# A fused cross-attention and expert kernel: context high parts stand in front of the exponential, the mask is made in two halves between copies, tokens get a second buffer

**Profiler page.** One profiled execution on the slowest core, in us unless ns is written; L12 is line 12 of the kernel. 1 busy time (PEld: TensorE's weight loads), 2 busy tenths in 40 slices (PEclk: granted clock), 3 DMA queues, 4 the chain that ended last, 5 costly groups with the idle time before them and its releaser, 6 DMA issues. The chain is left out here.

```text
span 1410.6 us, 23671 instructions
## 1 busy us (share of the span) xinstructions
PE 1269.9 (90%) x8625; PEld 1175.0 (83%) x8625; DVE 952.8 (68%) x2408; ACT 711.1 (50%) x1271; POOL 562.6 (40%) x532
## 2 busy tenths in 40 slices
PE   5899999999899999899998999998299999999996
PEld 4788888888889888898888988897188999998996
DVE  3566767667676677666767677756368777777774
ACT  4565665656655656556666566554023433333331
POOL 3142443443434443443434435334214543463342
PEclk8999999999999999999999999999599999999998
DMA  5856625345253344434444344431313212321200
GB/s 167 278 184 186 227 85 194 128 127 202 88 194 129 127 160 133 167 109 170 145 150 167 104 171 140 137 133 42 109 47 116 90 57 94 112 102 50 94 31 12
DMA packets 96706, 181.90 MB, mean 129 GB/s; under 512 B 8624, under 2 KB 76566, under 8 KB 96464
## 3 DMA queue, kind: packets, MB, share of 16 engines
q1 hardware_dynamic: 90448, 166.31, 35.5%
q0 software_dynamic: 6144, 14.09, 2.7%
HBM read 149.38 MB, written 33.82 MB: 130 GB/s over the span
## 5 line engine op out<-in xcount | busy, mean ns | idle before, releaser
L883 PE MATMUL outp<-ctx_hi,probsT_hi 128*128 128x256 f32 (+1 forms) x832 | 244.2, 294 | 0.0
L885 PE MATMUL outp<-ctx_hi,probsT_lo 128*128 128x256 f32 (+1 forms) x832 | 234.1, 281 | 0.0
L884 PE MATMUL outp<-ctx_lo,probsT_hi 128*128 128x256 f32 (+1 forms) x832 | 233.3, 280 | 0.0
L514 ACT ACTIVATE probsT_hi<-turn 128x512 fp32r<-128x512 f32 (+1 forms) x256 | 132.3, 517 | 183.1 <-PE turn L937 181.7
L883 PE MATMUL scores<-ctxT_hi,qkT_hi 128*128 128x402 f32 x512 | 204.7, 400 | 3.6 <-DVE rowmax L724 2.0
L643 DVE TENSOR_TENSOR probsT_lo<-turn,probsT_hi 128x512 fp32r<-128x512 f32 (+1 forms) x256 | 150.6, 588 | 80.0 <-ACT probsT_hi L514 74.8
L1198 ACT ACTIVATE hid_hi<-hid 128x512 fp32r<-128x512 f32 x128 | 80.9, 632 | 242.2 <-DVE hid L1246 242.2
L572 ACT ACTIVATE probs<-probs,negmax 128x1608 f32<-128x1608 f32 x64 | 105.0, 1641 | 161.0 <-DVE negmax L734 161.0
L885 PE MATMUL scores<-ctxT_hi,qkT_lo 128*128 128x402 f32 x512 | 181.9, 355 | 0.0
L884 PE MATMUL scores<-ctxT_lo,qkT_hi 128*128 128x402 f32 x512 | 181.9, 355 | 0.0
L883 PEld LDWEIGHTS outp<-ctx_hi,probsT_hi 128*128 128x128 f32 (+1 forms) x832 | 157.0, 189 | 2.8
(11 more groups left out here) (159 smaller groups left out, 3254.8 us busy)
## 6 DMA issues: line engine op xcount, KB each, us to landing
mask_in<-in_mask_BxSxS_ik SPq DMA_DIRECT2D x64, 800.5 KB, 4.8
ctxT_lo_raw<-in_ctx_1024T SPq DMA_DIRECT2D x32, 804.0 KB, 7.6
room<-in_L_ffn_w SPq DMA_DIRECT2D x16, 1024.0 KB, 5.7
ctx_lo_raw<-in_ctx SPq DMA_DIRECT2D x16, 896.0 KB, 7.3
ctx_lo_raw<-in_ctx SPq DMA_DIRECT2D x16, 640.0 KB
slots<-blank SPq DMA_DIRECT2D x8, 1040.0 KB, 10.8
rows<-slots SPq DMA_DIRECT2D x16, 520.0 KB, 3.5
room<-in_x SPq DMA_DIRECT2D x16, 512.0 KB, 4.8
```

What stands on the lines that cost most here:

```text
L514: a.activation(out, in_, kw.pop("func", ACT.Copy), **kw).then_inc(S["turn_evac"], 1)
L883: mm(out, w_hi, m_hi, start=first, stop=False)
L884: mm(out, w_hi, m_lo, start=False, stop=False)
L885: return mm(out, w_lo, m_hi, start=False, stop=last)
```

**Starting point.**

- median of 3 runs: 1408.62 us (1408.55 to 1408.97)
- profiled execution, its own time: 1412.77 us
- its span in the trace: 1410.6 us
- mean granted TensorE clock: 0.962 of full speed
- TensorE busy: 1269.9 us (90%)
- VectorE busy: 952.8 us (68%)
- ScalarE busy: 711.1 us (50%)
- GpSimd busy: 562.6 us (40%)

**Computes.**

```python
def xattn(queries, keys, values, mask):          # queries = layernorm(x), keys = values = ctx
    Q = queries @ Wq + bq; K = keys @ Wk + bk; V = values @ Wv + bv
    scores = jnp.einsum('bik,bjk->bij', Q, K) / SCALE
    scores = jnp.where(mask == 0, -jnp.inf, scores)
    probs = jax.nn.softmax(scores, axis=-1)
    context = jnp.einsum('bij,bjk->bik', probs, V)
    return layernorm(context) * ln_gamma + ln_beta

x = x + xattn(layernorm(x), ctx, ctx, mask)
xt = layernorm(x); gates = softmax(xt @ wg); e = argmax(gates)       # position in e by cumsum
out = x + gate * (relu(xt @ w1[e] + b1[e]) @ w2[e] + b2[e])          # 0 beyond an expert's capacity
```

**Modification.** On ScalarE, the mask of tile t is now made in step t itself, in two halves behind the second and third probability copies, and the mask's load for the next tile starts behind that. The context's high parts are made in three parts instead of two, two of them ahead of the exponential; one of the two turned-context high parts is ahead of it too. The token tile has two buffers; its normalisation moves from VectorE in r=1 to ScalarE in r=0, its statistics stand between the low parts of the probabilities in r=0, and the four bias sums of r=3 stand behind the exponential. On TensorE, the turn of the normalised tokens (r=1) and the query-key product (r=2) stand between the context products instead of behind them. GpSimd adds `beta` to the residual earlier, and the router's places come last on VectorE in r=3.

```diff
-HALVES = [(0, 7), (7, JT)]
+PARTS = [(0, 3), (3, 8), (8, JT)]
...
-        xb = keep["room"][:, JT:, :]
+        xb = [keep["room"][:, JT - n * QT:JT - n * QT + QT, :] for n in range(2)]
...
# ScalarE, step
                     if tile_ok(t - 1):
+                        probs_high(at, c)
+                    if tile_ok(t) and c in (1, 2):
+                        mask_prep(at, c - 1)
-                    if batch_ok(b + 1) and r == 3:
-                        act.wait_ge(S["kb_prod_set"], at.count(lambda t: t // QT + 2))
-                        a.activation(xb[:, c, :], xb[:, c, :], ACT.Copy, accum_out=kb_sum[:, c:c + 1]) \
-                            .then_inc(S["kb_sum_set"], 1)
+                if batch_ok(b + 1) and r == 1:
+                    for k in range(KT):
+                        g = ("xn", b + 1, k)
+                        evac(at, g, t, QT, xnT_hi[:, k, :], turn[TURN_NO[g] % 2][:])
+                if batch_ok(b + 1) and r == 2:
+                    ctxT_high(at, (b + 1) % 2, 1)
+                if batch_ok(b + 1) and r == 3:
+                    ctx_high((b + 1) % 2, 1, at.count(lambda t: t // QT + 2))
+                if batch_ok(b) and r == 0:
+                    ctx_high(b % 2, 2, at.count(lambda t: t // QT + 1))
                 if tile_ok(t):
                     act.wait_ge(S["max_neg"], at.count(lambda t: t + 1))
                     a.activation(probs[:], probs[:], ACT.Exp, bias=negmax[:, t % 2:t % 2 + 1],
...
+                if batch_ok(b + 1) and r == 2:
+                    qk_high(at, 0)
+                    ctx_high((b + 1) % 2, 0, at.count(lambda t: t // QT + 2))
+                    qk_high(at, 1)
                 if tile_ok(t - 3):
                     g = ("xn2", t - 3, 0)
                     evac(at, g, t, 1, xn2T[:].rearrange("p k q -> p (k q)"), turn[TURN_NO[g] % 2][:, 0:KT * P])
-                if tile_ok(t + 1):
-                    mask_prep(at)
-                if batch_ok(b + 1):
-                    high_part(at, (b + 1) % 2, r)
+                if batch_ok(b + 1) and r == 0:
+                    act.wait_ge(S["shift_set"], at.count(lambda t: t // QT + 2))
+                    for i in range(QT):
+                        xi = xb[(b + 1) % 2][:, i, :]
+                        last = a.activation(xi, xi, ACT.Identity, bias=shiftx[:, i:i + 1], scale=rstdx[:, i:i + 1])
+                    last.then_inc(S["xnorm_done"], 1)
+                if batch_ok(b + 1) and r == 1:
+                    ctxT_high(at, (b + 1) % 2, 0)
+                if batch_ok(b + 1) and r == 3:
+                    act.wait_ge(S["kb_prod_set"], at.count(lambda t: t // QT + 2))
+                    for i in range(QT):
+                        xi = xb[(b + 1) % 2][:, i, :]
+                        a.activation(xi, xi, ACT.Copy, accum_out=kb_sum[:, i:i + 1]).then_inc(S["kb_sum_set"], 1)
                 if tile_ok(t - 1):
                     act.wait_ge(S["sum_inv"], at.count(lambda t: t))
...
# VectorE, step: token_stats(0) to (3) behind probs_low(1), (2), (3) and the moments of tile t-3
+                stats = batch_ok(b + 1) and r == 0
...
+                if stats:
+                    token_stats(at, 0)
...
# behind the row maximum
+                if stats:
+                    token_moments(at)
...
-                    if r == 1:
-                        dve.wait_ge(S["rstdx"], at.count(lambda t: t // QT + 2))
-                        for i in range(QT):
-                            last = TS(xb[:, i, :], xb[:, i, :], mvx[:, i, 0:1], rstdx[:, i:i + 1],
-                                      ALU.subtract, ALU.mult)
-                        last.then_inc(S["xnorm_done"], 1)
+                if stats:
+                    dve.wait_ge(S["rstdx"], at.count(lambda t: t // QT + 2))
+                    STT(out=shiftx[:], in0=mvx[:, :, 0], scalar=-1.0, in1=rstdx[:], op0=ALU.mult, op1=ALU.mult) \
+                        .then_inc(S["shift_set"], 1)
...
# TensorE, step
+                if batch_ok(b + 1) and r == 1:
+                    xn_turn(at, 0)
                 if tile_ok(t - 1):
                     attend(at, 0, 2)
+                if batch_ok(b + 1) and r == 1:
+                    xn_turn(at, 1)
                 if tile_ok(t - 1):
                     attend(at, 2, 4)
...
+                if batch_ok(b + 1) and r == 2:
+                    qk_product(at, 0)
                 if tile_ok(t - 1):
                     attend(at, 4, 10)
+                if batch_ok(b + 1) and r == 2:
+                    qk_product(at, 1)
...
                 if tile_ok(t - 1):
                     attend(at, 10, JT)
-                if batch_ok(b + 1) and r == 2:
-                    qk_product(at, 0)
-                    qk_product(at, 1)
...
-                if batch_ok(b + 1):
-                    if r == 1:
-                        pe.wait_ge(S["xnorm_done"], at.count(lambda t: t // QT + 2))
-                        for k in range(KT):
-                            ...
```

More of the change, by code:

```diff
@@ L130, in turn_groups @@
         out += [("probs", t - 1, c) for c in range(NC)]
-    if tile_ok(t - 3):
-        out.append(("xn2", t - 3, 0))
     if batch_ok(b):
@@ L137, in turn_groups @@
             out += [("qk", b, 0), ("qk", b, 1)]
+    if tile_ok(t - 3):
+        out.append(("xn2", t - 3, 0))
     return out
@@ L262, in attention @@
         rstdx = sb("rstdx", [P, QT])
+        shiftx = sb("shiftx", [P, QT])
         row = [sb(f"row{n}", [P, QT, ROW]) for n in range(2)]
@@ L293, in attention @@
                      "turn_full turn_evac turn_low small_full small_read logits_read setup_done "
-                     "x_in ctxT_in0 ctxT_in1 ctx_in0 ctx_in1 mask_in xres_in0 xres_in1 xres_in2 xres_in3 "
+                     "x_in0 x_in1 ctxT_in0 ctxT_in1 ctx_in0 ctx_in1 ctx_in2 mask_in xres_in0 xres_in1 xres_in2 xres_in3 "
                      "scores_full mask_ready max_raw max_neg exp_done sum_inv "
@@ L297, in attention @@
                      "bn1_set mv1_set var1 rstd1 scaled_set x1_done bn2_set mv2_set var2 rstd2 xn2_done "
-                     "bnx_set mvx_set varx rstdx xnorm_done kb_prod_set kb_sum_set kb_set "
+                     "bnx_set mvx_set varx rstdx shift_set xnorm_done kb_prod_set kb_sum_set kb_set "
                      "best_set below_set gates_done tied_set pick_set onehot_done added_set count_set "
@@ L306, in attention @@
         ctxT_in = [S[f"ctxT_in{k}"] for k in range(KT)]
-        ctx_in = [S[f"ctx_in{h}"] for h in range(2)]
+        ctx_in = [S[f"ctx_in{h}"] for h in range(len(PARTS))]
+        x_in = [S[f"x_in{n}"] for n in range(2)]
         xres_in = [S[f"xres_in{n}"] for n in range(4)]
@@ L331, in load_ctx @@
             def load_ctx(nb, par):
-                for h, (j0, j1) in enumerate(HALVES):
+                for h, (j0, j1) in enumerate(PARTS):
                     full = min(j1, JF)
@@ L344, in _ @@
                     .then_inc(S["wqk_in"], 16)
-            sp.dma_start(xb[:], x_v[0]).then_inc(S["x_in"], 16)
+            sp.dma_start(xb[0], x_v[0]).then_inc(x_in[0], 16)
             for dst, src in ((wv, "wv"), (wg, "wg")):
@@ L351, in _ @@
             load_ctx(0, 0)
+            sp.dma_start(xb[1], x_v[1]).then_inc(x_in[1], 16)
             def step(at):
@@ L389, in step @@
                     load_ctx(at.value(lambda t: t // QT + 1), (b + 1) % 2)
[L390 to L394, removed]
+                if 0 <= b < NB - 2 and r == 0:
+                    sp.wait_ge(S["kb_sum_set"], at.count(lambda t: QT * (t // QT + 1)))
+                    sp.dma_start(xb[b % 2], x_v[at.value(lambda t: t // QT + 2)]).then_inc(x_in[b % 2], 16)
                 if t == W1_STEP:
@@ L439, in _, with low_part @@
             pool.wait_ge(S["bcast_in"], 48)
-            def low_part(at, par, r):
-                if r >= KT:
-                    j0, j1 = HALVES[r - KT]
+            def low_part(par, h, parts_done):
+                    j0, j1 = PARTS[h]
                     full = min(j1, JF)
-                    pool.wait_ge(S["ctx_hi_done"], at.count(lambda t: 2 * (t // QT + 1) + r - KT + 1))
+                    pool.wait_ge(S["ctx_hi_done"], parts_done)
                     last = g.tensor_tensor(out=ctx_lo[par][:, j0:full, :], in0=ctx_raw[par][:, j0:full, :],
@@ L463, in step @@
                     g.tensor_tensor(out=rstdx[:], in0=vex[:], in1=halves[:], op=ALU.pow).then_inc(S["rstdx"], 1)
+                if tile_ok(t - 1):
+                    pool.wait_ge(xres_in[(t - 1) % 4], at.count(lambda t: 16 * ((t - 1) // 4 + 1)))
+                    g.tensor_tensor(out=xres[(t - 1) % 4][:], in0=xres[(t - 1) % 4][:], in1=beta_all[:],
+                                    op=ALU.add).then_inc(S["xres_beta"], 1)
                 if tile_ok(t - 2):
@@ L469, in step @@
                     pool.wait_ge(S["turn_full"], at.count(nth(TURN_NO, ("xn", b + 1, 1), t, QT)))
-                    g.tensor_tensor(out=xb[:], in0=xb[:], in1=kbias[:].unsqueeze(1).broadcast_to([P, QT, D]),
+                    xk = xb[(b + 1) % 2]
```

(121 more changed lines are left out.)

**Estimate beforehand.** The prediction took TensorE to bound the attention part. Gains of 26.5 us (r=2) and 24 us (r=0 and r=1) make 50.5 us, and say 2 us from smaller waits gives 1356 us, range 1334 to 1385.

**Effect.** Change in run time: -4.7%.

| | before | after |
|---|---|---|
| median, us | 1408.80 (1408.55 to 1413.0, 4 runs) | 1344.41 (1341.49 to 1344.72, 4 runs) |
| ratio | | 0.9532, 95% interval 0.9509 to 0.9554 |
| span in the trace, us | 1410.6 | 1342.6 |
| mean granted TensorE clock | 0.962 | 0.975 |
| TensorE busy, us | 1269.9 | 1249.1 |

The kernel is faster by 4.7%, 64.4 us by the medians. Of the 68.0 us that the span lost, 47.2 us are idle time of TensorE and 20.8 us are busy time, although it does the same 8625 matmuls.

The account below looks back on a forecast made before the run.

Parts of the forecast that it names:

- the 64 us of waits: TensorE's waits at the turn of the attention output after a step's first score chunk: the most the change can win, about.
- the two kinds of wait: At that turn: 30 waits for ScalarE's context product copy (r=0, r=1), 37.5 us; 15 for turned tokens' low part (r=2), 26.5.
- the 26.5 us at the start of r=2: TensorE's 15 waits for the low part of the turned tokens, predicted to go entirely.
- 0.65 us of the wait stay at the start of r=1: TensorE's wait for ScalarE's copy of the context product, 1.25 us each before, was to shrink to some 0.65 us.
- 0.25 us at that of r=0: Same wait at r=0: 1.62 and 1.26 us leave ScalarE, four sums of at most 0.46 us come, about 0.25 us stays.
- The four normalisations: New ScalarE work ahead of the copy awaited at the start of r=1, at most 0.46 us each.
- the prediction's sum: For r=1: 1.62 and 1.53 us leave; four normalisations and up to 1.39 us of statistics come; some 0.65 us stays.
- a few tenths per batch: Gain from smaller TensorE waits behind the two large kinds, say 2 us in all.
- the terms of the sum: Gains of 26.5 us at r=2, 24 us at r=0 and r=1, and say 2 us from smaller waits.
- The rival: Mask halves, about 0.81 us, delay ScalarE's copies and TensorE 0.5 us twice in 64 steps: about 1420 us; slower 0.06.
- the 0.93 us gap: ScalarE's gap ahead of a copy, into which each mask half of about 0.81 us was to go.

**Why the prediction held in its direction and range, and where its steps failed.**

**The main cause.** The kernel became 64.4 us faster (1408.8 to 1344.4 us) because ScalarE's mask, 1.62 us in each step, no longer stands between the exponential and the copy of the context product, on which TensorE waits at the next step's start. With the mask put back there and the rest of the change kept, the kernel took 1409.7 us, a ratio of 0.9961 to the kernel before, where the change has 0.9532: 60.4 us of the gain went. The move needs the rest of the change, as the last paragraph of this part says. The gain has two parts, both of that lateness: TensorE's waits in the attention stage fell from 76.8 to 32.7 us (44.1 us), and the 11 stretches at the lower TensorE clock that followed such waits went, 18.7 us. Together 62.8 us of the 64.1 us by which the stage shortened between its first and last copy of the context product (929.1 to 865.0 us); the remaining 4 us of the span's 68.0 us lie ahead of it and behind it. (Below, r is a step's place in its batch of four, 0 to 3.)

**That the change can win the 64 us of waits at the turn of the attention output, "and little more".** Right about the place: the two kinds of wait there were 64.0 us and are 8.5 us. The number held too, but by luck: the 64.4 us are 44.1 us of waits, since new waits came elsewhere, and 18.7 us of clock, which the prediction put at nothing. These waits had a second cost, in the clock behind them. With extra matmuls of no use in those waits the kernel before ran 14.4 us faster, and the granted clock of its attention stage rose from 0.98 to 1.00. The Trainium skill says, under "TensorE: Matmul & The Clock Gate", section "What's actually happening", that "the default state is throttled, and activity releases the throttle"; the trace agrees: the granted clock fell to 0.5 behind 11 of 43 waits of 1.19 to 1.73 us, and behind none of them when work stood in them.

**That the 26.5 us at the start of r=2 go, "because the tokens are turned among the context products".** The wait went, but for another reason. With the turn put back behind the products the kernel took 1357.0 us, 7.9 us worse than the change by the ratios (0.9588 against 0.9532), and the wait was 0.18 us, not 1.72. With the mask alone moved in the kernel before it was 0.2 us as well (2.9 us in 14 waits), and with the mask alone put back into the changed kernel TensorE waited 1.17 us at this place again. The trace named the low part of the turned tokens, since that came last; but before it stood ScalarE's high part, ready to start 1.36 us earlier (turn done at 533.48, copy begun at 534.84), and ScalarE was late by the mask.

**That 0.65 us of the wait stay at the start of r=1, and 0.25 us at that of r=0.** At r=0 nothing stays: the copy came 1.7 us earlier in the step before it (13.18 to 11.47 us). At r=1 0.58 us stay, but this hit is luck. The prediction had ScalarE's copy come some 0.6 us earlier in the step; it came 0.66 us later (12.53 to 13.19 us, medians), and the step grew from 13.52 to 14.17 us. The wait shrank all the same, because TensorE itself lost 0.9 us to new waits earlier in that step. Two terms failed. The four normalisations were priced at no more than 0.46 us each and took 0.59 us each, 2.08 us together, behind a further 0.28 us of waiting for their operand. And the row maximum, with the exponential behind it, began 1.2 us later in the step (5.49 to 6.71 us). The statistics are some 0.77 us of that, about the 0.7 us that the prediction's sum needs: the row maximum began at 6.26 us where the context's high parts of r=0 and r=3 were put back and VectorE was in time. The other 0.45 us are a term that the prediction did not have. With the router's places last in r=3, VectorE makes the low part of the turned attention output 1.26 us into r=0 instead of 0.42 us, and everything behind it comes later. That reading is the trace's; no run put the places back alone.

**That smaller waits give "a few tenths per batch".** Wrong in sign. In r=0 the normalised row of tile t-3 comes behind the later row maximum and the statistics on VectorE: a new wait of 0.7 us there, 9.8 us in all; and the turn among the products waits 4.5 us in all for a free bank. So the waits fell by 44.1 us and not by 52.5 us: the terms of the sum were too high by 8.4 us for waits, and a term of 18.7 us for the clock was missing. The two partly cancel; this is how 1356 us came within 12 us of 1344.4 us.

**The rival, that each mask half holds up the probability copy behind it and so TensorE (1420 us).** It didn't happen. A half costs 0.96 us, not the 0.81 us that halving 1.62 us gives, and so more than the 0.93 us gap; yet it starts 0.1 us before the copy ahead of it ends (474.20 against 473.70 + 0.60), each copy still kept pace with TensorE, and TensorE waits 1.4 us in the whole run for a low part of the probabilities at their turns. The Trainium skill, "ScalarE: Activation LUTs", section "What ACT_TABLE_LOAD costs", gives about 280 ns + 0.833 ns per column for an activation with a bias operand, by which an estimate for 804 columns is 950 ns; the trace has 957 ns. By that rule a split pays the fixed part twice: ScalarE's mask time rose from 104.0 to 122.3 us.

**What the other parts are for.** The mask's move doesn't work alone: put into the kernel before by itself it gave only 1.1% (1398.9 us, ratio 0.9888). By the trace the load of the next turned context, issued behind the next mask's load, then left SyncE 2 us later in the step and reached ScalarE too late in every batch (3.15 us in the one looked at), with a wait of 1.9 to 3.9 us in TensorE and a stretch at the lower clock at each of the 14. The change makes these high parts a step later. The context parts ahead of the exponential bring 22.0 us: with those of r=0 and r=3 behind it again the kernel took 1368.1 us, and TensorE waited 29 times for the copy, 37.4 us. The turn among the products brings 7.9 us. These shares overlap and are not to be added: each is what is lost if that part alone is missing. The moved normalisation was not undone by itself.

**What to carry to other kernels.**

An engine that is half idle can set the pace of a full one: look at what stands, in its fixed order, between the event it waits for and the result the busy engine needs, and move what is needed later into gaps ahead of that event, with its loads' issue order checked too. A wait's named releaser is only the last link; follow that releaser's own wait back before choosing what to move. Where a dense TensorE stands still, look at the granted clock behind the wait: a wait that is followed by the lower clock may cost twice what its row says (here 18.7 us on top of 61.2 us, over 43 waits). And a wait that shrinks is no proof that its releaser became earlier: compare the length of the step, as here at r=0, where the wait halved and the step grew.

**What the hardware showed that was not expected.**

A wait of 1.2 to 1.7 us in a dense stretch of TensorE was followed, in 11 of 43 cases, by some 3.4 us at the lower clock (granted clock 0.5), a loss of 1.7 us on top. With the mask alone moved, there was such a stretch at each of 14 waits of 1.9 to 3.9 us. Of the single waits of at most 0.9 us in the kernel after, none was followed by one. But that is no safe length: with the three context parts put right behind the exponential, it came in 5 of 14 steps behind two or three waits of 0.5 to 0.7 us within 5 us. Which of the shorter waits it strikes was not settled. Eleven turns of no use in the wait kept the clock at 1.00.
